# A macaron transformer block on one core: the order of vector and tensor work at the end of attention

## The edit

In the last set VectorE no longer adds the bias `bmb` to all four chunks of `x` first. It normalises the values of chunk 0, then adds the bias to chunk 0; the other three chunks get theirs behind the statistics of chunk 0 and ahead of the normalising of chunk 1. On TensorE, the first up product of the second stage is issued ahead of the values of the last two units, and its gate product stays behind them.

```diff
-                def up(self, c, f, between=lambda: None):
+                def gate_only(self, c, f):
                     s, g = self.s, c * NF + f
                     ge(pe, s["sg_ready"], g)
                     self.product(ps[:, G_BANK, :], wgh[:, f, :], wgl[:, f, :], c).then_inc(s["g_psum"], 1)
-                    between()
+
+                def up_only(self, c, f):
+                    s, g = self.s, c * NF + f
                     ge(pe, s["su_done"], g - 1)
                     self.product(ps[:, U_BANKS[f % 2], :], wuh[:, f, :], wul[:, f, :], c).then_inc(s["u_psum"], 1)
+
+                def up(self, c, f, between=lambda: None):
+                    self.gate_only(c, f)
+                    between()
+                    self.up_only(c, f)
...
+            pe.wait_ge(xa_added, 2)
+            second.up_only(0, 0)
             pv(NN * NU - 2)
             pv(NN * NU - 1)
             second.turn_weights(0, FRONT_BANK2)
-            pe.wait_ge(xa_added, 2)
             pe.wait_ge(o_ready, 2 * NN)
-            second.up(0, 0)
+            second.gate_only(0, 0)
...
-            for c in range(NCH):
-                ins = dve.tensor_tensor(xs(c), xs(c), bmb[:].unsqueeze(1).broadcast_to([P, TC, D]), ALU.add)
-            step(ins)
+            def add_bias(c):
+                return dve.tensor_tensor(xs(c), xs(c), bmb[:].unsqueeze(1).broadcast_to([P, TC, D]), ALU.add)
+
             for i in range(TC):
                 normalise(0, i, PROJ_BANKS[i % 3])
+            step(add_bias(0))
             add_out(0, PROJ_BANKS[0])
             dve.wait_ge(xa_added, 1)
             second.stats(0)
+            for c in range(1, NCH):
+                ins = add_bias(c)
+            step(ins)
             for i in range(TC):
                 normalise(1, i, PROJ_BANKS[i % 3])
```

## The program it belongs to

```python
x = x + 0.5 * ffn(layernorm(x))
x = x + attn(layernorm(x))
x = x + 0.5 * ffn(layernorm(x))

def attn(x):                                   # 16 heads of 8
    scores = q @ k.T / 8 ** 0.5                # causal mask
    return (softmax(scores) @ v) @ Wm + bm

def ffn(x):                                    # 16 experts of 64, top 2, and a shared one of 256
    h = silu(x @ We_gate) * (x @ We_up)
    y = sum(top-2 gates * (h @ We_down))
    return y + sigmoid(x @ Wsg) * (silu(x @ Ws_gate) * (x @ Ws_up)) @ Ws_down
```

## Baseline

| what | value |
|---|---|
| median of 3 runs | 467.84 us (467.48 to 467.91) |
| profiled execution, its own time | 468.07 us |
| its span in the trace | 466.4 us |
| TensorE busy | 437.0 us (94%) |
| VectorE busy | 364.4 us (78%) |
| ScalarE busy | 314.5 us (67%) |
| GpSimd busy | 175.0 us (38%) |
| chain that ended last | TensorE 73%, VectorE 9%, ScalarE 7%, issue 5%, GpSimd 4% |
| TensorE idle ahead of the values of the last unit but one | 0.90 us, ended by GpSimd's mask |
| ScalarE idle ahead of the exponentials at 328.43 us, in the last set | 1.15 us, ended by TensorE's scores |

### One profiled run, no edit

The page is one execution under the profiler, slowest core; times in us unless marked ns, Lnnn a source line. Parts: engine busy times, 40 slices in busy tenths (PEclk is TensorE's granted clock), DMA queues, the critical chain, the costliest instruction groups (busy, mean ns, idle before and its releaser), DMA issues.

```text
span 466.4 us, 8550 instructions
## 1 busy us (share of the span) xinstructions
PE 437.0 (94%) x3084; PEld 235.5 (51%) x3084; DVE 364.4 (78%) x770; ACT 314.5 (67%) x628; POOL 175.0 (38%) x189
## 2 busy tenths in 40 slices
PE   1889999999999899999999999999998999999995
PEld 0556666676563323232323232323436777767673
DVE  2958777778869789999999999998537686877753
ACT  5364667665564688888888888887786555464543
POOL 5165555544562503030303031313213454454553
PEclk9999999999999899999999999999999999999999
DMA  8730000311651330202020200000000000000000
GB/s 242 164 71 12 0 3 0 119 63 42 198 213 51 111 112 3 93 2 92 2 93 2 92 2 3 3 2 2 0 2 1 1 1 0 2 24 22 1 22 23
DMA packets 21598, 22.07 MB, mean 47 GB/s; under 512 B 2962, under 2 KB 17170, under 8 KB 21556
## 3 DMA queue, kind: packets, MB, share of 16 engines
q1 hardware_dynamic: 21556, 21.53, 15.1%
HBM read 11.74 MB, written 9.44 MB: 45 GB/s over the span
## 4 chain that ended last, share of the span: by engine, by line
PE 73%; DVE 9%; ACT 7%; issue 5%; POOL 4%; DMA 1%; POOLq 0%; DVEq 0%; ACTq 0%
PE ps L1027 15%; PE ps L1013 10%; PE ps L795 7%; PE ps L980 7%; PE ps L797 6%; PE ps L796 6%; ACT pr L771 4%; PE ps L862 3%; PE ps L856 3%; PE ps L843 3%; PE ps L857 3%; POOL hl L496 2%; PE ps L990 2%; PE ps L919 1%; DVE pr L1238 1%
## 5 line engine op out<-in xcount | busy, mean ns | idle before, releaser
L771 ACT ACTIVATE pr<-ps 128x512 f32<-128x512 f32 (+2 forms) x320 | 153.7, 569 | 29.5 <-PE ps L1013 28.0
L496 POOL TENSOR_TENSOR hl<-pr,hh 128x512 fp32r<-128x512 f32 x79 | 102.1, 1294 | 94.7 <-ACT hh L596 94.7
L1325 DVE TENSOR_REDUCE m<-ps 128x2 f32<-128x1024 f32 (+1 forms) x96 | 108.3, 1172 | 1.6 <-PE ps L990 0.4
L1228 DVE TENSOR_TENSOR pr<-ps,pr 128x512 f32<-128x512 f32 x80 | 55.1, 688 | 53.5 <-ACT pr L566 42.0
L535 POOL TENSOR_SCALAR_AFFINE_SELECT pr<-pr 128x512 f32<-128x512 f32 x64 | 41.5, 661 | 142.8 <-ACT pr L771 142.8
L566 ACT ACTIVATE pr<-ps 128x512 f32<-128x512 f32 x80 | 47.7, 596 | 64.5 <-PE ps L797 63.6
L1013 PE MATMUL ps<-Qs,Ks 50*128 50x512 bf16 (+3 forms) x384 | 83.6, 330 | 3.4 <-ACT pr L771 2.9
L1027 PE MATMUL ps<-pr,Vs 128*9 128x512 f32 (+3 forms) x768 | 80.9, 494 | 1.2 <-POOL pr L535 1.2
L980 PE MATMUL ps<-Ks,Qs 48*128 48x512 bf16 (+3 forms) x384 | 71.9, 329 | 1.4 <-DVE mmx L1325 0.7
L1013 PEld LDWEIGHTS ps<-Qs,Ks 50*128 50x128 bf16 x384 | 25.1, 93 | 79.9 <-ACT pr L771 70.3
L1238 DVE TENSOR_TENSOR pr<-ps,pr 128x512 f32<-128x512 f32 x80 | 54.2, 680 | 1.7 <-POOL hl L496 1.5
(11 more groups left out here) (136 smaller groups left out, 618.4 us busy)
## 6 DMA issues: line engine op xcount, KB each, us to landing
rows<-oT SPq DMA_DIRECT2D x48, 128.0 KB
Qs<-rows SPq DMA_DIRECT2D x16, 256.0 KB, 3.6
Ks<-rows SPq DMA_DIRECT2D x16, 256.0 KB, 4.1
rows<-pads SPq DMA_DIRECT2D x2, 1024.0 KB, 11.3
x<-in_x SPq DMA_DIRECT2D x1, 768.0 KB, 10.4
out_dram<-x SPq DMA_DIRECT2D x3, 256.0 KB, 2.3
oT<-in_w_gate SPq DMA_DIRECT2D x1, 640.0 KB, 5.3
oT<-in_w_up SPq DMA_DIRECT2D x1, 640.0 KB, 6.5
```

The lines of the kernel that those rows point to most:

```text
L496: pool.tensor_tensor(hl[:, g % 2, :], hidden(ffn_sems.index(s), g), hh[:, g % 2, :].bitcast(F32), ALU.subtract)\
L771: act.activation(pr[:, U % NPB, h:h + n, 0:w], ps[:, st_bank(i), 0:n * w].rearrange("k (h q) -> k h q", h=n), ACT.Exp)\
L1228: dve.tensor_tensor(su[:, g % 3, :], ps[:, U_BANKS[f % 2], :], sg[:, f % 2, :], ALU.mult).then_inc(s["su_done"], 1)
L1325: dve.reduce_max(old[:, pair:HQ:PAIRS], ps[:, banks[0]:banks[1] + 1, 0:w], AX.X).then_inc(a_done, 1)
```

## A guess before measuring

Around the change neither TensorE nor ScalarE was taken to have slack, and TensorE to bound the second stage. Sum: 467.84 - 1.36 + 1.55 - 0.53 = 467.50 us, about no change; range 466.3 to 468.2 us.

## Measured

About level: a run takes 0.36% less time than it did.

| | before | after |
|---|---|---|
| median of 12 runs | 467.77 us | 466.17 us (465.64 to 466.96) |
| ratio | | 0.9964, 95% interval 0.995 to 0.9977 |
| profiled execution, its own time | 468.07 us | 465.97 us |
| its span in the trace | 466.4 us | 464.2 us |

The kernel became 1.6 us faster by the medians, 0.36% by the ratio of the runs. The two profiled executions differ by more, 2.1 us, because the one of after was already 0.61 us ahead when it reached the changed code. So the traces are read from a mark: the start of the first turns of chunk 0 in the last set (a turn is a group of four transposes on TensorE; three of them stand in the first line).

What follows compares the result with a forecast made beforehand.

Steps and rivals of the forecast that it cites:

- The wait ahead of the fourth turn of chunk 0: Last set, TensorE: with the adds gone, the first normalised block is ready before TensorE asks for it; minus 1.36 us.
- The collision of the three moved adds with GpSimd's power for rstd: Behind chunk 0's variance: the power ends 0.87 us behind all three adds, and ScalarE's normalisation waits; plus 1.55 us.
- the other outcome: GpSimd gets its turn between the adds, the plus falls away: near 465.95 us; no separate chance given.
- The early up product: Ahead of the last values: fills TensorE's idle 0.90 us, so the next gate product waits only for the first SiLU; minus 0.53 us.
- Nothing given back: From the end of attention on: a shift passes into the second stage, which TensorE bounds; no size of its own.

## Afterwards

### Why the prediction was wrong

The main cause of the gain is that VectorE normalises the finished outputs ahead of the bias adds: TensorE stood idle for 1.36 us for the normalised block, and that wait is gone. The kernel went from 467.77 to 466.17 us. The forecast was 467.5 us, no change, with 466.3 us as the lower end; the time lies 0.13 us below that end. The traces are compared from the first turns (transposes) of chunk 0 in the last set, which stand just ahead of the changed code.

- **The wait ahead of the fourth turn of chunk 0.** It was forecast to go, for 1.36 us. It went: the turn stands 1.43 us nearer to the first ones, and the statistics of chunk 0 reach GpSimd 1.37 us earlier. Right.
- **The collision of the three moved adds with GpSimd's power for rstd.** It was forecast to cost 1.55 us, and this is the step that failed. Right was that the power becomes longer and that ScalarE's normalisation waits for it. Wrong was how long GpSimd is held: the three adds were taken for one stretch of 1.87 us, and the power was forecast to end 0.87 us behind the last of them. GpSimd's power was held by the one instruction that was running, not by the row of them: it ended 0.87 us behind the end of the first add, 0.34 us ahead of the end of the last, and took 1.37 us instead of 1.01 us. Together with the multiplication behind it (0.32 instead of 0.20 us, while the last add ran) the collision cost 0.48 us. With the three adds made one instruction the power took 2.44 us, 1.43 us more than alone, the normalisation began as late as before the change, and the kernel took 467.46 us: the forecast's price fits that kernel. With the adds moved to where GpSimd is idle the power took 1.01 us again, and the kernel 465.7 us.
- **The wrong comparison.** The price came from a row at 75 us, where the power took 1.99 us beside a VectorE operation of 1.59 us. That was one instruction of 1024 elements per partition; the moved adds are three of 512. The forecast named the other outcome, GpSimd getting its turn between the adds, and gave 465.95 us for it, but held it the less likely. It priced that outcome at nothing, where the wait for the first add and the longer multiplication cost 0.48 us.
- **The early up product.** It was forecast to save 0.53 us, and the traces show 0.64 us; put in alone the kernel took 467.31 us against 467.86 us. The mechanism was right: the product fills the idle time ahead of the last values. The forecast left 0.17 us between the end of the first SiLU and the second gate product, and 0.05 us lie there (352.41 to 352.46).
- **Nothing given back.** From the first gate product of the second stage to the end, the trace of after loses next to nothing: it is 1.53 us ahead at the second gate product and 1.49 us when the last store is issued. That step was right.

The sum with the measured terms is 467.77 - 1.37 + 0.48 - 0.64 = 466.24 us, against 466.17 us measured. An agreement this close is in part luck. For the kernels that hold the early product the gain by the medians and the gain in the trace behind those first turns agree within 0.2 us; for the VectorE part without it they do not, as told below.

The Trainium skill bears on the term that failed. Its "SBUF — State Buffer", section "SBUF: two separate sides", has the port pair that VectorE and GpSimd share locked "for the whole instruction", with the other engine fully blocked meanwhile; a VectorE instruction with two SBUF inputs takes it against a GpSimd operation that reads SBUF. For GpSimd's power the traces agree: it ended 0.87 us behind the end of the instruction that held it, with one add as with three. An estimate of the power's price by that rule is the rest of one add, 0.50 us from 332.83 to 333.33, less the 0.14 us of the power (1.01 less 0.87) that does not have to wait: 0.36 us, as measured.

What stays open: with the VectorE part alone the runs gave 468.08 and 467.91 us, no gain against 467.86 and 468.05 us, though both traces are 0.8 to 0.9 us shorter behind the change. With the same part and the three adds out of GpSimd's way the runs gave 467.0 us, a gain of 1.05 us where the trace shows 1.38 us. So the worth of the VectorE part is read from the traces. In the one trace taken at a lower mean clock (0.992), TensorE's clock stood at 1.2 GHz for 6.8 us at the start of attention, far ahead of the changed code, against 3.4 us in the kernel before; about half of the 0.82 us that this trace is late ahead of the change was lost at the full clock. Why that program does so more often than the others was not found.

### What to carry to other kernels

Where a small GpSimd operation lies on the path, look at the VectorE instructions beside it that read two operands from SBUF: here the wait of a power of 128x4 went by the length of the one that was running, not by their sum. Beside VectorE's reciprocals and multiplications, which take one operand from PSUM, the same power took 1.01 us. So cut such work into short instructions, or move it to a stretch where GpSimd has nothing to do. The cutting helped a small operation only: a mask over 128x512 waited for a whole row of adds. And ask of every block of work ahead of a wait whether the waiting engine needs it: the bias adds were needed late, and stood first.

### What the runs showed of the hardware that was not expected

- The power for rstd ended 0.87 us behind the VectorE instruction that held it in three places: behind an add of 128x512 in the changed kernel (333.33 to 334.20), one of 128x1536 with the adds made one (334.23 to 335.10) and a subtraction of 128x1024 in the kernel before (76.73 to 77.60). It had started 0.50, 1.57 and 1.12 us ahead of that instruction's end, which plays no part.
- A wide GpSimd operation did not profit from the gaps in the same way. In the kernel before, a mask over 128x512 that takes 0.64 us otherwise ran beside the four adds, began at 325.14, and took 2.15 us; it ended about 0.49 us behind the last add. Why the mask did not get in between two adds, as the power did, is not shown. Beside the single add of chunk 0 in the changed kernel a mask took 1.06 us and ended 0.50 us behind it. The first two lines are from the views of single lines (minimum, median and maximum length) and the timeline of before, the third is from the timeline of after.

```profile
L535 POOL TENSOR_SCALAR_AFFINE_SELECT pr<-pr x64: 636/637/2152, 160.0 to 350.0; 128x512 f32<-128x512 f32 x64
...
325.14 2.84 POOL L535 TENSOR_SCALAR_AFFINE_SELECT pr<-pr 128x512 f32<-128x512 f32 x2 [0.90 <-ACT pr L771]
```

```profile
326.73 1.06 POOL L535 TENSOR_SCALAR_AFFINE_SELECT pr<-pr 128x512 f32<-128x512 f32 x1 [1.56 <-ACT pr L771]
```

- VectorE waits for GpSimd too. In the kernel before, a VectorE subtraction of 128x1024 with both operands in SBUF began four times while GpSimd's own subtraction of 128x512 was running. It took 1.74 us where 0.66 us of that were still to come, and 1.59 us where 0.51 us were, and each time it ended 1.08 us behind GpSimd's end. The row of 1.59 us at 75 us, from which the forecast took its price, is one of the four. Two of them, from the timelines of before, 81 to 85 us and 109 to 114 us:

```profile
81.59 1.30 POOL L496 TENSOR_TENSOR hl<-pr,hh 128x512 fp32r<-128x512 f32 x1 [2.47 <-ACT hh L596]
...
82.23 1.74 DVE L1288 TENSOR_TENSOR oT<-oT 128x1024 bf16<-128x1024 f32 x1
...
110.12 1.28 POOL L496 TENSOR_TENSOR hl<-pr,hh 128x512 fp32r<-128x512 f32 x1 [1.77 <-ACT hh L596]
...
110.89 1.59 DVE L1288 TENSOR_TENSOR oT<-oT 128x1024 bf16<-128x1024 f32 x1
```

- VectorE's adds did not wait in this way: they took 671 to 674 ns before and 680 to 684 ns after. In the kernel before, the last two of the four began at 325.52 and 326.13, behind the mask's start at 325.14, and went ahead of it. The Trainium skill's "SBUF — State Buffer", section "SBUF: two separate sides", lets whichever of the two engines starts first hold the pair. The four subtractions agree with that; the two adds that began behind the mask and were not held up do not.
